# Loading a matrix in rows of 64 KB through a ring of five half rows, with one accumulator

## What was changed

The four separate buffers of 32 KB per partition become one ring of five halves, 32 KB per partition each. adj is stored in rows of 8 MiB, 64 KB to each partition, two to a chunk. A row goes into two neighbouring places of the ring by one transfer. Where a row would wrap around the end of the ring (every fifth), it is loaded as two halves with semaphores of their own; so is the last row. A row is issued when the place of its second half is free. TensorE still counts halves as it consumes them, but waits for a whole row. All wide chunks use one accumulator, one tile of sums and one folded tile, and a chunk is folded right behind its products. The result is written over x. The tile of results goes, and with it 16 KB per partition. The last columns come in 13 parts instead of 15, all in the ring.

```diff
--- before.py
+++ after.py
@@ -10,7 +10,7 @@
 COLS = 512
 CHUNKS = N // COLS
 J = COLS // P
-SLOTS = 4
+SLOTS = 2
 PB = NB // SLOTS
 NARROW = 2
 LAST_J = J // NARROW
@@ -19,12 +19,17 @@
 LAST_SLOTS = NB // LAST_PB
 FINAL = CHUNKS - 2 + NARROW
 GROUP = 4
+
+RING = 5
+HALF = PB // 2
+ROWS = (CHUNKS - 1) * SLOTS
+HALVES = NB // HALF
 P_DROP = 0.1
 KEEP = 1.0 - P_DROP
 EPS = 1e-5
 
 
-PARTS = ((26, 6), (15, 17), (14, 11, 7), (2, 8, 6, 5, 4, 3, 2, 2))
+PARTS = ((26, 21, 17), (14, 11, 9, 8, 6, 5, 4, 3, 2, 2))
 
 
 def graph_layernorm(nc, x, adj, adj_last, u, out):
@@ -44,36 +49,39 @@
         def sem(name):
             return ctx.enter_context(nc.semaphore(name))
 
-        pieces = [sb(f"piece{s}", [P, PB, COLS]) for s in range(SLOTS)]
+        ring = sb("ring", [P, RING * HALF, COLS])
         x_sb = sb("x_sb", [P, NB, D])
         xdrop = sb("xdrop", [P, NB, D])
-        rows = sb("rows", [P, NB, D])
         node_sum = sb("node_sum", [P, 2, NB])
+        late_free = sb("late_free", [P, 1])
         fold = sb("fold", [P, D])
         lift = sb("lift", [P, P])
         eps = sb("eps", [P, 1])
         eps_lifted = sb("eps_lifted", [P, 1])
-        sums_T = sb("sums_T", [P, 2, COLS])
+        sums_T = sb("sums_T", [P, COLS])
         y = sb("y", [P, J, D])
         squares = sb("squares", [P, J, D])
         square_sum = sb("square_sum", [P, J])
         std = sb("std", [P, J])
         rstd = sb("rstd", [P, J])
         acc = [pb(f"acc{i}", [P, COLS]) for i in range(2)]
-        folded = [pb(f"folded{i}", [P, J, D]) for i in range(2)]
+        folded = pb("folded", [P, J, D])
 
         lifted = pb("lifted", [P, LAST_J, COLS])
 
-        narrow = [piece[:, :, :].rearrange("p b i -> p (b i)").rearrange("p (b i) -> p b i", i=LAST_COLS)
-                  for piece in pieces]
-
-        parts = [(s, sum(sizes[:n]), size) for s, sizes in enumerate(PARTS) for n, size in enumerate(sizes)]
-
-        piece_in = [sem(f"piece_in{s}") for s in range(SLOTS)]
+        narrow = ring[:, :, :].rearrange("p b i -> p (b i)").rearrange("p (b i) -> p b i", i=LAST_COLS)
+
+        parts = [(m, sum(sizes[:n]), size) for m, sizes in enumerate(PARTS) for n, size in enumerate(sizes)]
+
+
+
+        row_in = [sem(f"row_in{w}") for w in range(RING)]
+        wrap_in = sem("wrap_in")
+        late_in = sem("late_in")
         part_in = [sem(f"part_in{n}") for n in range(len(parts))]
         x_in = sem("x_in")
         u_in = sem("u_in")
-        piece_used = sem("piece_used")
+        half_used = sem("half_used")
         narrow_done = sem("narrow_done")
         sums_copied = sem("sums_copied")
         half_copied = sem("half_copied")
@@ -104,25 +112,64 @@
             sp.dma_start(x_sb[:, :, :], x[:, :, :]).then_inc(x_in, 16)
             sp.dma_start(xdrop[:, :, :], u[:, :, :]).then_inc(u_in, 16)
 
-            def load(c, s):
-                sp.dma_start(pieces[s][:, :, :], adj[c * SLOTS + s, :, :, :]).then_inc(piece_in[s], 16)
-
-            for s in range(SLOTS):
-                load(0, s)
-            with sp.Fori(1, CHUNKS - 1) as c:
-                for s in range(SLOTS):
-
-                    sp.wait_ge(piece_used, c * SLOTS + (s + 1 - SLOTS))
-                    load(c, s)
-            for n, (s, b, size) in enumerate(parts):
-                if b == 0:
-                    sp.wait_ge(piece_used, (CHUNKS - 2) * SLOTS + s + 1)
-                sp.dma_start(narrow[s][:, b:b + size, :], adj_last[s, :, b:b + size, :]).then_inc(part_in[n], 16)
+            def load(r, w, first, halves, arrived):
+
+                place = (2 * w + first) % RING
+                sp.dma_start(ring[:, place * HALF:(place + halves) * HALF, :],
+                             adj[r, :, first * HALF:(first + halves) * HALF, :]).then_inc(arrived, 16)
+
+            def whole(r, w):
+                load(r, w, 0, 2, row_in[w])
+
+            def wrapped(r, w):
+
+                sp.wait_ge(half_used, r * 2 - (RING - 1))
+                load(r, w, 0, 1, row_in[w])
+                sp.wait_ge(half_used, r * 2 - (RING - 2))
+                load(r, w, 1, 1, wrap_in)
+
+            WRAP = RING // 2
+            whole(0, 0)
+            whole(1, 1)
+            load(2, WRAP, 0, 1, row_in[WRAP])
+            sp.wait_ge(half_used, 1)
+            load(2, WRAP, 1, 1, wrap_in)
+            for w in range(WRAP + 1, RING):
+                sp.wait_ge(half_used, w * 2 - (RING - 2))
+                whole(w, w)
+            with sp.Fori(1, ROWS // RING - 1) as t:
+                for w in range(RING):
+                    r = t * RING + w
+                    if w == WRAP:
+                        wrapped(r, w)
+                    else:
+
+                        sp.wait_ge(half_used, r * 2 - (RING - 2))
+                        whole(r, w)
+            for w in range(RING):
+                r = ROWS - RING + w
+                if w == WRAP:
+                    wrapped(r, w)
+                elif w < RING - 1:
+                    sp.wait_ge(half_used, r * 2 - (RING - 2))
+                    whole(r, w)
+                else:
+                    sp.wait_ge(half_used, r * 2 - (RING - 2))
+                    load(r, w, 0, 1, row_in[w])
+                    load(r, w, 1, 1, late_in)
+            for n, (m, b, size) in enumerate(parts):
+
+                end = (m * LAST_PB + b + size - 1) // (2 * HALF)
+                sp.wait_ge(half_used, 2 * ROWS - (RING - 1) + end)
+                sp.dma_start(narrow[:, m * LAST_PB + b:m * LAST_PB + b + size, :],
+                             adj_last[m, :, b:b + size, :]).then_inc(part_in[n], 16)
             sp.wait_ge(rows_ready, FINAL + LAST_J)
-            sp.dma_start(out[:, NB - LAST_J:NB, :], rows[:, NB - LAST_J:NB, :]).then_inc(stored, 16)
+            sp.dma_start(out[:, NB - LAST_J:NB, :], x_sb[:, NB - LAST_J:NB, :]).then_inc(stored, 16)
 
         @block.gpsimd
         def _(pool):
+
+            nc.gpsimd.memset(late_free[:, :], 0.0).then_inc(late_in, (ROWS // RING - 1) * 16)
             nc.gpsimd.memset(eps[:, :], EPS).then_inc(eps_ready, 1)
             nc.gpsimd.memset(eps_lifted[:, :], EPS * KEEP * KEEP).then_inc(eps_ready, 1)
             nc.gpsimd.memset(fold[:, :], 0.0).then_inc(fold_zero, 1)
@@ -148,65 +195,58 @@
                                             start=(k < 2), stop=(k >= NB - 2))
                 return last
 
-            def multiply(c, i, s):
-                pe.wait_ge(piece_in[s], c * 16 + 16)
-                products(i, pieces[s], s * PB, PB, COLS).then_inc(piece_used, 1)
-
-            def fold_rows(c, i, nj=J):
+            def fold_rows(c, nj=J):
 
                 pe.wait_ge(sums_copied, c + 1)
                 for j in range(nj):
-                    last = nc.tensor.matmul(folded[i][:, j, :], sums_T[:, i, j * P:j * P + P], fold[:, :],
+                    last = nc.tensor.matmul(folded[:, j, :], sums_T[:, j * P:j * P + P], fold[:, :],
                                             start=True, stop=True)
                 last.then_inc(folded_ready, 1)
 
-            def wide(c, i):
-                multiply(c, i, 0)
-                fold_rows(c - 1, 1 - i)
-                for s in range(1, SLOTS):
-                    multiply(c, i, s)
-
-            for s in range(SLOTS):
-                pe.wait_ge(dropped, s + 1)
-                multiply(0, 0, s)
             pe.wait_ge(fold_ready, 1)
-            wide(1, 1)
-            with pe.Fori(1, (CHUNKS - 2) // 2) as t:
-                for i in range(2):
-                    c = t * 2 + i
-
-                    pe.wait_ge(sums_copied, c - 1)
-                    wide(c, i)
-            pe.wait_ge(sums_copied, CHUNKS - 3)
-            wide(CHUNKS - 2, 0)
+            with pe.Fori(0, (CHUNKS - 1) // RING) as f:
+
+                for v in range(RING):
+                    for n in range(HALVES):
+                        h = v * HALVES + n
+                        cycle = f * (HALVES // 2) + h // (2 * RING)
+                        w = h % (2 * RING) // 2
+                        if h % 2 == 0:
+                            pe.wait_ge(row_in[w], cycle * 16 + 16)
+                        elif w == RING // 2:
+                            pe.wait_ge(wrap_in, cycle * 16 + 16)
+                        elif w == RING - 1:
+                            pe.wait_ge(late_in, cycle * 16 + 16)
+                        if v == 0:
+                            pe.wait_ge(dropped, n + 1)
+                        place = h % RING
+                        products(0, ring[:, place * HALF:(place + 1) * HALF, :], n * HALF, HALF,
+                                 COLS).then_inc(half_used, 1)
+
+                    fold_rows(f * RING + v)
 
             for m in range(NARROW):
-                c = CHUNKS - 1 + m
-                i = c % 2
-                pe.wait_ge(sums_copied, c - 1)
-                for n, (s, b, size) in enumerate(parts):
-                    if s // LAST_SLOTS != m:
+                for n, (of, k0, size) in enumerate(parts):
+                    if of != m:
```

(95 more changed lines are left out.)

## The program it belongs to

```python
# x, u: (8192, 64) float32; adj: (8192, 8192) float32
keep = (u >= 0.1).astype(x.dtype)
x_drop = x * keep / (1.0 - 0.1)
x = x + jnp.matmul(adj, x_drop)
m = jnp.mean(x, axis=-1, keepdims=True)
v = jnp.var(x, axis=-1, keepdims=True)
out = (x - m) / jnp.sqrt(v + 1e-05)
```

## Baseline

| | |
|---|---|
| time, median of 3 runs | 648.72 us (648.71 to 648.93) |
| time of the profiled execution | 648.84 us |
| its span in the profile | 647.0 us |
| mean granted TensorE clock | 0.941 |
| PE, PEld busy | 508.7 us (79%), 178.3 us (28%) |
| DVE, ACT busy | 54.1 us (8%), 17.8 us (3%) |
| DMA | 11817 packets, 274.86 MB, mean 425 GB/s |
| queue of the loads | 11232 packets, 98.2% of the time of 16 engines |
| chain that ended last | DMA 78%, PE 19%, SyncE's queue 1% |

### Its profile

One profiled execution on the slowest core, in us unless ns is written; L12 is line 12 of the kernel. 1 busy time (PEld: TensorE's weight loads), 2 busy tenths in 40 slices (PEclk: granted clock), 3 DMA queues, 4 the chain that ended last, 5 costly groups with the idle time before them and its releaser, 6 DMA issues.

```text
span 647.0 us, 5206 instructions
## 1 busy us (share of the span) xinstructions
PE 508.7 (79%) x2308; PEld 178.3 (28%) x2308; DVE 54.1 (8%) x104; ACT 17.8 (3%) x42; POOL 1.3 (0%) x11
## 2 busy tenths in 40 slices
PE   0587888778977887868967988778968779778896
PEld 0132322222222222312222222222322223222463
DVE  1930100001010010100001000010100101000010
ACT  0000100000000000000000000000000000000000
POOL 0000000000000000000000000000000000000000
PEclk9997988989997988989899788999899899898999
DMA  9999999999999999999999999999999999999996
GB/s 373 434 424 438 431 426 438 428 429 435 427 434 431 431 434 429 434 434 429 434 431 430 435 431 427 438 431 425 440 429 427 438 429 429 438 427 430 424 417 240
DMA packets 11817, 274.86 MB, mean 425 GB/s; under 512 B 1312, under 2 KB 1440, under 8 KB 3104
## 3 DMA queue, kind: packets, MB, share of 16 engines
q1 hardware_dynamic: 11232, 272.70, 98.2%
q10 hardware_dynamic: 576, 2.03, 0.8%
HBM read 272.63 MB, written 2.10 MB: 425 GB/s over the span
## 4 chain that ended last, share of the span: by engine, by line
DMA 78%; PE 19%; SPq 1%; another core or an unknown queue 1%; issue 0%; ACT 0%; DVE 0%; DVEq 0%
DMA piece<-adj 74%; PE acc L147 19%; DMA piece<-adj_last 4%; SPq L108 0%; SPq L120 0%; DVE rows L331 0%; ACT squares L261 0%; PE lifted L206 0%; SPq L105 0%; SPq L104 0%; ACT sums_T L256 0%; DVE rstd L329 0%; ACT std L265 0%; DVEq L328 0%
## 5 line engine op out<-in xcount | busy, mean ns | idle before, releaser
L147 PE MATMUL acc<-piece,xdrop 128*64 128x512 f32 (+1 forms) x2176 | 491.9, 607 | 134.4 <-DMA piece<-adj 132.1
L147 PEld LDWEIGHTS acc<-piece,xdrop 128*64 128x64 f32 x2176 | 162.3, 145 | 452.2 <-issue 303.6
L302 DVE SCALAR_TENSOR_TENSOR y<-folded,x_sb 128x256 f32<-128x256 f32 (+1 forms) x16 | 6.7, 416 | 555.2 <-PE folded L159 555.2
L227 ACT COPY sums_T<-acc 128x512 f32<-128x512 f32 x15 | 8.8, 586 | 367.4 <-PE acc L147 367.4
L159 PEld LDWEIGHTS folded<-fold,sums_T 128*128 128x128 f32 x124 | 15.0, 191 | 12.1 <-issue 12.1
L159 PE MATMUL folded<-fold,sums_T 128*128 128x64 f32 x124 | 17.2, 281 | 0.0
L219 ACT ACTIVATE std<-square_sum,eps 128x4 f32<-128x4 f32 (+1 forms) x16 | 4.8, 297 | 176.0 <-DVE square_sum L309 176.0
L313 DVE TENSOR_TENSOR rows<-y,rstd 128x256 f32 (+2 forms) x16 | 6.7, 417 | 1.6
L306 DVE TENSOR_TENSOR squares<-y 128x256 f32<-128x256 f32 (+1 forms) x16 | 6.7, 417 | 0.6
L309 DVE TENSOR_REDUCE square_sum<-squares 128x4 f32<-128x256 f32 (+1 forms) x16 | 6.6, 412 | 0.5
L288 DVE SCALAR_TENSOR_TENSOR xdrop<-xdrop,x_sb 128x1024 f32<-128x1024 f32 x4 | 4.9, 1220 | 13.5 <-DMA xdrop<-u 13.5
(11 more groups left out here) (21 smaller groups left out, 5.8 us busy)
## 6 DMA issues: line engine op xcount, KB each, us to landing
piece<-adj SPq DMA_DIRECT2D x60, 4096.0 KB, 31.5
piece<-adj_last SPq DMA_DIRECT2D x1, 3328.0 KB, 29.8
piece<-adj_last SPq DMA_DIRECT2D x1, 2176.0 KB, 31.5
x_sb<-x SPq DMA_DIRECT2D x1, 2048.0 KB, 7.8
xdrop<-u SPq DMA_DIRECT2D x1, 2048.0 KB, 12.2
piece<-adj_last SPq DMA_DIRECT2D x1, 1920.0 KB, 26.6
piece<-adj_last SPq DMA_DIRECT2D x1, 1792.0 KB, 24.8
out<-rows ACTq DMA_DIRECT2D x3, 512.0 KB, 15.1
```

The costliest lines, as they stand in the source:

```text
L147: last = nc.tensor.matmul(acc[i][D * h:D * h + D, 0:cols], xdrop[:, k, :], piece[:, b, :], start=(k < 2), stop=(k >= NB - 2))
L227: nc.scalar.copy(sums_T[:, i, :], acc[i][:, :]).then_inc(sums_copied, 1)
L302: nc.vector.scalar_tensor_tensor(out=y[:, 0:nj, :], in0=folded[i][:, 0:nj, :], scalar=1.0 / KEEP, in1=x_sb[:, bass.ds(block0, nj), :], op0 ...
```

## A guess before measuring

The prediction took the transfer of adj to bound the kernel. Savings of 1.8 us from packets and 0.2 us from the last columns sum to 2.0 us; it forecast 646.9 us, range 645.3 to 649.0.

## Measured

The kernel needs nearly the same time, 0.25% less.

With the change the kernel takes 647.17 us (median of 11 runs, 646.76 to 647.82) against 648.77 us before (11 runs, 648.70 to 648.97). The ratio is 0.9975, with a 95% interval of 0.9968 to 0.9983: faster by 1.6 us, or 0.25%.

What follows compares the result with a forecast made beforehand.

Steps and rivals of the forecast that it cites:

- main step: In the adj transfers, a 64 KB row going as one packet saves about 10 ns once per row, 1.8 us in all.
- the step on the end of the kernel: Behind the last part of the last columns, the tail stays the same chain; no time was put on it.
- the estimate of 10 ns: Fixed cost per packet in the adj transfers, from two points: 432 GB/s in the steady stretch, 409 GB/s near the end.
- 0.2 us for 13 parts instead of 15: At the last columns, loading them in 13 parts instead of 15 saves another 0.2 us.
- off the path: Beside the transfers, PE work, copy and fold (some 1.5 us per chunk) fit into idle time; writing over x is free.
- The strongest way to the other side: PE at half clock takes 14 us or more per first half, queue runs dry, end at 652 us; slower had chance 0.14.
- the chain behind the last part: At the kernel's end, the tail after the last part of the last columns was to be the same chain as before.
- idle for up to 5 us: PE, waiting for 8 MiB at once, idles up to 5 us instead of 2.6, so more halves start at low clock.

## Afterwards

### Why the prediction was right

The prediction was 646.9 us (645.3 to 649.0), and the time was 647.17 us. Its main step held, the step on the end of the kernel was off, and part of the nearness of the number is luck.

**The main cause: fewer, larger packets in a kernel that is bound by transfers.** The prediction put a saving of about 10 ns on each packet, 1.8 us in all. With the transfers kept whole but cut into packets of 32 KB again, the kernel took 648.74 us against 647.17 us with the change and 648.72 us before. So the packets are worth 1.57 us, the whole measured gain of 1.6 us. The trace has 1216.7 ns for a packet of 32 KB and 2421.1 ns for one of 64 KB, 12.3 ns saved per pair; since packets overlap a little, some 9 ns of it reach the time.

That the estimate of 10 ns came this near is partly luck. It read the rate of 409 GB/s near the end as that of packets of 4 KB. By the packet records those that start in that stretch hold 4.9 KB on average, with a store of the results among them, and the same working would then give 12 ns. Also, 2.0 us off 648.72 us is 646.7 us and not the 646.9 us that was forecast; no term stands for the 0.2 us between.

The Trainium skill (DMA: Bandwidth & Descriptors, Where 436 GB/s comes from) puts the ceiling of the 16 ports at 435.2 GB/s. The traces agree: the long steady stretches here show 430 to 435 GB/s and none more. By this ceiling the most that any size of packet could have brought, from 432 GB/s up, is 0.7%, an estimate.

**What the parts of the last columns are worth stays open.** The prediction added 0.2 us for 13 parts instead of 15. With every row loaded in halves of 32 KB, but with the 13 parts, the ring and the one accumulator, the kernel took 648.54 us against 648.72 us, within its interval (0.9989 to 1.0007). That is as large as the term and can't be told from zero. The parts alone were not tried. In the profile of that kernel the last packet of the loads ends 0.19 us earlier than before, and profiles with the same transfers differ by 0.13 us there.

**The ring, the in-place result and the one accumulator are off the path,** as the prediction said. One accumulator put into the kernel before left it at 648.75 us (before: 648.72 us). With ring, one accumulator and in-place result all kept and only the packets cut again, the time was that of before. The 16 DMA engines never ran dry: from 34 to 636 us never fewer than 16 packets were in flight, before and after. The strongest way to the other side was that PE, at half clock, would take 14 us or more for a first half, leave the queue dry and end the kernel at 652 us. It didn't occur. PE did run below the full clock more often (mean granted clock 0.918 instead of 0.941), but its slowest pair of halves took 16.94 us, where two at the full clock take 13.95 us, so that no half took more than some 10 us.

**The end of the kernel was not the same.** The prediction had the chain behind the last part unchanged, and let PE idle for up to 5 us before 8 MiB had landed. The work behind the last products did stay the same (4.5 us), but PE came to those products late. It idled for up to 9.3 us, since it had used up all that had landed when a row came whole. In the middle of the kernel that was free, as the transfers went on. But the row before the last landed whole at 580 us, 65 us from the end, and behind it PE had a backlog: it worked from 580 to 641 us without waiting for a transfer again, at first below the full clock (mean granted clock 0.65 in 578 to 588 us), and ended last in the place of the transfers. The last packet of the loads ended 1.91 us earlier than before, but the kernel ended 6.04 us behind it instead of 5.68 us. With this one row loaded as two halves PE started on it 7.9 us earlier, waited for the last parts again, and the kernel took 646.88 us with a spread of 0.20 us instead of 647.17 us with 1.06 us. The backlog thus took back 0.36 us in the profiled run and likely 0.2 to 0.3 us at the median, where the intervals overlap, and it accounts best for the wider spread.

### What to carry to other kernels

In a kernel whose DMA engines are busy all the time, the number of packets can be a cost of its own. Here it was some 9 ns for each packet saved per engine, 0.25% of the time from 32 to 64 KB. It can be estimated before a change from two stretches with packets of different size, if the sizes are those of the packets that really start in these stretches. Larger transfers also come in larger lumps. That was free here while the engine behind them had slack. At the end it left that engine behind, and cutting the last large transfer in two again likely brought 0.2 to 0.3 us and steadier times.

### What the runs showed of the hardware

- One packet of 64 KB per partition row goes through undivided, in 2421 ns; a packet of 32 KB takes 1217 ns, one of 4 KB 160 ns, and a semaphore write 9 ns.
- The duration of a packet overstates what it costs in a full queue: of 12.3 ns saved per pair about 9 ns were gained in time. The overlap of packets from 34 to 590 us sums to 1.84 us per engine with packets of 32 KB and to 1.22 us with 64 KB.
- Transfers of 8 MiB instead of 4 MiB, with packets of the same size, changed nothing that the intervals can show (648.74 us with whole rows, 648.54 us with halves, 648.72 us before).
